# The rotary angles of a two-layer transformer kernel: one row loaded and spread by TensorE, and the lists of the engines anew

**Profile.** How to read it: one execution, slowest core, us unless ns; L and a number is a source line. 1 busy time by engine, 2 the same in 40 slices (tenths; PEclk the granted TensorE clock), 3 DMA queues, 4 the chain that set the end, 5 groups by cost and what they waited for, 6 DMA issues and landing times. The chain is left out here.

```text
span 206.9 us, 2862 instructions; the slowest of 8 cores (202.9 to 206.9 us)
## 1 busy us (share of the span) xinstructions
PE 167.3 (81%) x816; PEld 110.8 (54%) x816; DVE 170.5 (82%) x343; ACT 143.7 (69%) x374; POOL 31.6 (15%) x55
## 2 busy tenths in 40 slices
PE   0578992599897829779796799899997998989755
PEld 0425340224254514457474478788864678868544
DVE  0736989999999999999999739947689999859990
ACT  2457959847758823395779789979999986535352
POOL 4102150000004220033200340033030101100000
PEclk9999699589999997999999999999999999999996
DMA  4799400000000000000000000000000000000101
GB/s 93 118 236 278 163 2 0 0 3 0 0 0 0 3 0 0 2 2 0 0 0 0 3 0 0 2 3 3 0 0 3 0 2 0 0 3 2 51 24 30
DMA packets 7264, 5.30 MB, mean 26 GB/s; under 512 B 1232, under 2 KB 6480, under 8 KB 7248
## 3 DMA queue, kind: packets, MB, share of 16 engines
q1 hardware_dynamic: 7248, 5.11, 9.7%
HBM read 4.58 MB, written 0.52 MB: 25 GB/s over the span
## 5 line engine op out<-in xcount | busy, mean ns | idle before, releaser
L1323 PE MATMUL ps<-wguT,hqcol 128*128 128x352 f32 x64 | 22.9, 491 | 1.1 <-ACT hqcol L764 1.1
L1895 DVE TENSOR_TENSOR_SCAN state<-beta,outer 128x512 f32<-128x512 f32 x16 | 18.4, 1200 | 0.0
L1710 DVE SCALAR_TENSOR_TENSOR hid<-hidcol,hid 128x704 f32<-128x704 f32 (+2 forms) x22 | 17.5, 794 | 0.7 <-ACT hidcol L581 0.2
L1323 PEld LDWEIGHTS ps<-wguT,hqcol 128*128 128x128 f32 x64 | 12.5, 204 | 7.5 <-issue 3.8
L1243 PE MATMUL ps<-hcol,wb_rep 128*128 128x512 f32 x8 | 7.5, 1094 | 6.5 <-ACT hcol L642 6.5
L456 POOL TENSOR_TENSOR rstd_of_z<-squares_z,minus_half 128x2 f32<-128x2 f32 x4 | 4.5, 1132 | 47.2 <-ACT zn L630 47.2
L771 ACT ACTIVATE th<-ps 128x352 f32<-128x352 f32 x16 | 7.3, 465 | 4.3 <-PE ps L1323 4.3
L1300 PE MATMUL ps<-enter_and_gained_centers,x_and_x_columns 128*128 128x256 f32 x32 | 9.2, 389 | 1.2 <-ACT ucol L642 0.8
L1970 DVE TENSOR_TENSOR hid<-th,ps 128x352 f32<-128x352 f32 x16 | 8.0, 516 | 2.2 <-ACT th L771 1.8
L456 POOL TENSOR_TENSOR rstd_of_f<-squares_f,minus_half 128x2 f32<-128x2 f32 x8 | 5.9, 734 | 25.5 <-ACT hq L630 25.5
L1228 PE MATMUL ps<-rope,wqk 128*64 128x512 f32 x32 | 8.9, 677 | 0.8 <-DVE rope L1875 0.8
(11 more groups left out here) (270 smaller groups left out, 505.2 us busy)
## 6 DMA issues: line engine op xcount, KB each, us to landing
xa<-in_x SPq DMA_DIRECT2D x2, 256.0 KB, 6.2
const<-in_const SPq DMA_DIRECT2D x1, 512.0 KB, 7.0
state<-in_wmod SPq DMA_DIRECT2D x1, 384.0 KB, 9.0
out<-xa SPq DMA_DIRECT2D x3, 128.0 KB, 1.9
outer<-in_wqk SPq DMA_DIRECT2D x1, 256.0 KB, 4.2
state<-in_wmod SPq DMA_DIRECT2D x1, 256.0 KB, 7.3
ex<-in_w_gate_up SPq DMA_DIRECT2D x2, 128.0 KB, 5.8
hid<-in_w_gate_up SPq DMA_DIRECT2D x2, 128.0 KB, 4.2
```

Source lines behind the costliest of these rows:

```text
L1323: t_.matmul(bank(f"f{l}_{'gu'[g]}{t}", u)[:, 0:I_FF], hqcol[l][:, toks(u)][:, t * P:(t + 1) * P], wguT[:, l, g, :], start=True, stop=True) ...
L1710: return v.scalar_tensor_tensor(dst, mag, low, dst, ALU.max, (ALU.add, ALU.subtract)[part])
L1895: return v.tensor_tensor_scan(state[:, m, c, :], beta[:, m, :], src, 0.0, ALU.mult, ALU.add)
```

**Old kernel.**

- time, 3 runs: 210.23 us median (207.65 to 219.4)
- the profiled execution: 208.69 us, span of the slowest core 206.9 us
- spans of the 8 cores: 202.9 to 206.9 us
- busy share: PE 81%, DVE 82%, ACT 69%, POOL 15%
- granted TensorE clock, mean of the core: 0.958
- DMA: 5.30 MB, nearly all in the first 26 us

**Task.**

```python
h = layernorm(x) * (1 + ca) + sa                  # ca, sa: modulation, silu(c) @ wmod
q, k, v = h @ Wq.T, h @ Wk.T, h @ Wv.T            # 32 heads of 4
cos, sin = cos(t * inv_freq), sin(t * inv_freq)   # 2 frequencies, 256 tokens: 4 x 256 numbers
rope(u) = [u1 * cos - u2 * sin, u1 * sin + u2 * cos]
phi_q, phi_k = elu(rope(q)) + 1, elu(rope(k)) + 1
S = S * beta + phi_k * v;  K = K * beta + phi_k   # a recurrence over the tokens
y = sum_m mix_m * (phi_q . S) / (phi_q . K + eps)
x = x + ga * layernorm(x_in + y @ Wout.T + bout)
x = x + gb * down(silu(gate(h2)) * up(h2))        # h2 = layernorm(x) * (1 + cb) + sb, operands in blocks
# layer 2: an RWKV time mix and channel mix, then again a feed-forward part
```

**Patch.** The load of the 128-row table goes. One row of it (4 KB) is loaded as the second transfer of the queue, into partition 0 of `qshare`, a tile that is first used later. TensorE multiplies a row of ones by it in two matmuls of 512 columns, which puts it into all 128 partitions of PSUM, and ScalarE copies it from there into the old place. The centring matrix is loaded after the second pair's input and has a semaphore of its own. The lists of all four engines and the map of PSUM banks are made anew.

```diff
+        angle_row = qshare[0:1, :, :].rearrange("p m t -> p (m t)")
...
             sp.dma_start(cT[:, :, :], a["cT"]).then_inc(s_cond, 16)
+            angles_at = CONST_AT["angles"][0]
+            sp.dma_start(angle_row, a["const"][0:1, angles_at:]).then_inc(s_turn, 16)
             sp.dma_start(x_of_pair(0), x_v[0, :, :, :]).then_inc(s_x[0], 16)
...
-            sp.dma_start(center, a["const"][:, P:2 * P]).then_inc(s_ident, 16)
...
-            angles_at = CONST_AT["angles"][0]
-            sp.dma_start(const[:, angles_at:], a["const"][:, angles_at:]).then_inc(s_turn, 16)
             sp.dma_start(x_of_pair(1), x_v[1, :, :, :]).then_inc(s_x[1], 16)
+            sp.dma_start(center, a["const"][:, P:2 * P]).then_inc(s_center, 16)
...
+            def angles_out(k):
+                act.wait_ge(s_angle_mm, k + 1)
+                s.activation(cst("angles")[:, k * TOK:(k + 1) * TOK], bank("m_angle", k), ACT.Copy).then_inc(s_angle, 1)
...
+            def spread_angles(k):
+                pe.wait_ge(s_turn, 16)
+                pe.wait_ge(s_set_pool, POOL_SETUP)
+                t_.matmul(bank("m_angle", k), ones[0:1, :], angle_row[:, k * TOK:(k + 1) * TOK], start=True, stop=True).then_inc(s_angle_mm, 1)
...
             def a2x(i, q):
-                dve.wait_ge(s_turn, 16)
+                dve.wait_ge(s_angle, 2)
```

TensorE's list, its start:

```diff
+            spread_angles(0)
+            spread_angles(1)
+            pe.wait_ge(s_angle, 1)
             first_modulation()
             turn_x0(0)
             a1(0)
             a3b(0, 0)
             a3b(0, 1)
-            pe.wait_ge(s_bm_th, 1)
             a3m(0)
+            pe.wait_ge(s_x0c, 1)
             a2(0, 0)
+            modulations(0)
```

ScalarE's, its start:

```diff
             condition()
+            angles_out(0)
+            angles_out(1)
+            first_modulation()
             repeat_value(0)
-            first_modulation()
             repeat_value(1)
```

VectorE's, its start:

```diff
+            a1s(1, 0)
             a2x(0, 0)
             a2x(0, 1)
-            a1s(1, 0)
             a1s(1, 1)
             a1s(1, 2)
+            weight_scales(0, 0, 0)
+            weight_scales(0, 0, 1)
+            weight_scales(0, 0, 2)
+            weight_scales(0, 0, 3)
+            weight_scales(0, 1, 0)
+            weight_scales(0, 1, 1)
+            weight_scales(0, 1, 2)
+            weight_scales(0, 1, 3)
             a2p(0, 0)
+            center_output()
             scales(0)
+            gates()
+            round_weights(0, 0, 0)
```

More of the change, by code:

```diff
@@ L95, in before @@
         eng.wait_ge(sem, (turn - copies + 1) * per_turn)
[L98 to L102, removed]
[4 rows of a table removed]
-        2, 12, 2), "f1_x": (10, 12, 8), "f1_xt": (4, 10), "m_b": (10, 10), "m_g": (12, 2), "mod": (6, 10), "mod_a":
-        (6,), "w_d0": (8, 4), "w_d1": (0, 12), "w_d2": (14, 0), "w_g": (6, 12), "w_u": (4, 6), "x2_rows": (0, 2, 0, 8)}
+BANK = {"a_b0": (10, 4), "a_b1": (6, 10), "a_den": (6, 2), "a_fk": (4, 0), "a_fq": (6, 4), "a_mix": (14, 4), "a_n": (6, 8),
+        "a_nT": (6, 10), "a_s0": (2, 10), "a_s1": (8, 0), "a_v0": (0, 8), "a_v1": (8, 12), "a_x0T": (4, 14), "a_x1":
+        (10, 8, 10, 14), "a_z": (6, 12, 2, 14), "a_zT": (8, 14, 6, 12), "c_f0": (8, 4, 6, 8), "c_f1": (2, 12, 8, 2),
+        "c_fr": (4, 10, 14, 14), "c_g": (12, 8, 12, 2), "c_k": (2, 14, 4, 0), "c_mT": (14, 14, 0, 14), "c_nT": (10, 4,
+        10, 2), "c_r": (0, 14, 10, 8), "c_row": (12, 2, 2, 14), "c_v": (2, 10, 4, 10), "c_vk": (14, 14, 0, 0), "c_x":
[4 rows of a table added]
+        "f1_x": (6, 2, 0), "f1_xt": (8, 2), "m_angle": (0, 14), "m_b": (4, 0), "m_g": (0, 10), "mod": (12, 14),
+        "mod_a": (0,), "w_d0": (4, 12), "w_d1": (12, 4), "w_d2": (0, 12), "w_g": (8, 4), "w_u": (2, 0), "x2_rows": (6,
+        8, 6, 14)}
 def build(nc, a, out):
@@ L497, in _ @@
             power_a0(0)
+            mixed_weights(0)
+            pad_hidden(0)
             power_a0(1)
             shift_a0()
-            mixed_weights(0)
             mixed_weights(1)
-            pad_hidden(0)
             mixed_weights(2)
+            mixed_weights(3)
+            halve_values()
             power_z0(0)
@@ L606, in diagonals @@
                     act.wait_ge(s_gates, 4)
-                act.wait_ge(s_ident, 32)
+                act.wait_ge(s_ident, 16)
                 if l == 1 and k == 2:
@@ L916, in _ @@
             condition()
+            angles_out(0)
+            angles_out(1)
+            first_modulation()
             repeat_value(0)
-            first_modulation()
             repeat_value(1)
             repeat_beta()
-            x0_columns(0)
             a1(0, 0)
             a1(0, 1)
+            x0_columns(0)
+            a1b(0)
             a3(0, 0)
             a3s(0, 0)
+            a3(0, 1)
             a3c(0, 0)
-            a3(0, 1)
-            a1b(0)
+            a3s(0, 1)
+            a3m(0)
             a2(0, 0)
-            a3s(0, 1)
             modulations(0)
+            weight_magnitudes(0, 0)
+            modulations(1)
+            a3t(0)
             a3c(0, 1)
-            modulations(1)
-            x0_columns(1)
+            weight_magnitudes(0, 1)
             decay()
+            a1n()
+            a2(0, 1)
             diagonals(0, 0)
[L937 to L942, removed]
             diagonals(0, 1)
             diagonals(0, 2)
+            x0_columns(1)
+            a1(1, 0)
+            gained_out(0, 0)
+            a1(1, 1)
             diagonals(1, 0)
-            weight_magnitudes(0, 0)
-            diagonals(1, 1)
             gained_out(0, 1)
-            diagonals(1, 2)
-            a1(1, 1)
             table(EXP_LOG)
             a5(0)
-            weight_magnitudes(0, 1)
-            a2(1, 0)
+            diagonals(1, 1)
+            diagonals(1, 2)
             table(EXP)
@@ L957, in _ @@
             a3(1, 1)
+            a3s(1, 0)
+            a2(1, 0)
             a2(1, 1)
             weights_out(0, 0)
-            a3s(1, 0)
             gained_out(1, 0)
+            weights_out(0, 1)
+            a3c(1, 0)
             a3s(1, 1)
-            a3c(1, 0)
-            weights_out(0, 1)
+            weights_out(0, 2)
+            a3c(1, 1)
+            gained_out(1, 1)
             a3m(1)
-            a3c(1, 1)
             a5y(0)
-            weights_out(0, 2)
+            weights_out(0, 3)
             a3t(1)
             a6s(0)
-            gained_out(1, 1)
             a6s(1)
             a6n(0)
-            a1b(1)
+            weights_out(0, 4)
             a7(0)
             a6n(1)
-            weights_out(0, 3)
-            weights_out(0, 4)
+            a1b(1)
             b1v(0, 0)
@@ L990, in _ @@
             a5y(1)
+            b4(0, 0)
             a6s(2)
-            b4(0, 0)
             a6s(3)
@@ L1000, in _ @@
             b5(0, 0)
+            weight_magnitudes(1, 1)
             b1v(0, 2)
@@ L1024, in _ @@
             c3(0)
+            c4(0, 2)
             c4(0, 3)
@@ L1032, in _ @@
             c1v(1)
+            c5s(0)
             b4(0, 2)
-            c5s(0)
             c1(1)
@@ L1043, in _ @@
             b3(0, 3, 0)
-            b3(0, 3, 1)
             c6h(0)
             c6(0, 0)
+            b3(0, 3, 1)
             c6(0, 1)
@@ L1049, in _ @@
             c4(1, 1)
+            c4(1, 2)
             c3(1)
@@ L1052, in _ @@
             c4e(1, 0)
-            c4(1, 2)
+            weights_out(1, 1)
             c4(1, 3)
             c4e(1, 1)
+            b5(0, 2)
             b4(0, 3)
-            b5(0, 2)
-            weights_out(1, 1)
+            b6c(0, 2)
             c4l(1)
-            b6c(0, 2)
             c1v(2)
@@ L1063, in _ @@
             b5(0, 3)
+            c1(2)
             b1v(1, 0)
             c5m(1)
-            c1(2)
             b6c(0, 3)
@@ L1074, in _ @@
             c6(1, 0)
+            c6(1, 1)
             c2(2)
-            c6(1, 1)
             table(EXP)
@@ L1086, in _ @@
             c4e(2, 1)
-            weights_out(1, 2)
+            c3(2)
             c2s(3)
             b1v(1, 1)
-            c3(2)
+            weights_out(1, 2)
             c2n(3)
-            weights_out(1, 3)
             table(SILU)
             b3(1, 0, 0)
+            weights_out(1, 3)
+            b1(1, 1)
             c2(3)
-            b1(1, 1)
             b3(1, 0, 1)
@@ L1115, in _ @@
             c3(3)
+            c6h(2)
             b3(1, 1, 0)
-            c6h(2)
+            b3(1, 1, 1)
             c6(2, 0)
-            b3(1, 1, 1)
             c6(2, 1)
@@ L1136, in _ @@
             b5(1, 1)
+            b6c(1, 0)
             b1(1, 3)
-            b6c(1, 0)
             b4(1, 2)
@@ L1194, in gained @@
                 pe.wait_ge(s_diag, 3 * l + k + 1)
+                if k == 0:
+                    pe.wait_ge(s_center, 16)
                 t_.matmul(bank(("m_g", "m_b")[k], l), (center, ones[:, :])[k], diag[l][k].rearrange("p u h -> p (u h)"),
                           start=True, stop=True).then_inc(s_gained_mm, 1)
+            def spread_angles(k):
+                pe.wait_ge(s_turn, 16)
```

(235 more changed lines are left out.)

25 lines of the change are left out of this document (3 added, 22 removed), and 8 rows, old and new, of the table BANK.

**After the run.** New time over old: 1.0102, so slower.

| | before | after |
|---|---|---|
| runs | 20 | 20 |
| median of all runs | 214.75 us (207.04 to 221.27) | 209.88 us (209.41 to 223.71) |
| median of the undisturbed runs | 207.8 us | 209.8 us |
| after to before | | 1.0102, 95% interval 1.0087 to 1.0117 |
| profiled execution: time, span of the slowest core | 208.69, 206.9 us | 209.49, 207.7 us |

The kernel became slower by 1.0%, about 2 us. The ratio compares undisturbed executions; the medians of all runs do not, since about half of the runs of before have one die some per cent late, and only one of the runs after has.

A forecast was written before the change was run, and what follows sets the result against it. It took the input queue to bound the start: 3.4 less 0.45, about 3.0 us gained, plus 0.5 for the filled wait, about as much lost in the middle; from a base between 208.7 and 210.2 to 206.5 us, range 203.0 to 210.5.

The forecast's parts named there:

- the sign of the load's effect: At the start: the new load was to make the kernel faster, the product with the angles starting some 3.0 us earlier.
- The queue bounds the start: At the start: the input queue is the limit; about 508 KB less on it lands later weights about 2 us earlier.
- the 3.4 us wait for the table is on the path: VectorE idles 3.38 us for the 512 KB table before the product with the angles; removing this gains about 3.0 us.
- The extra issue costs 0.45 us on the path: At the start: one more issue ahead of x delays x, its statistics and hcol by about 0.45 us.
- Spread and copies are free: At the start: two matmuls and two copies fall into time TensorE and ScalarE wait for x, costing nothing.
- The scales of the weights fill VectorE's wait for the exponentials: Ahead of the first phi: weight scales may fill VectorE's 1.9 us wait for the exponentials; 0.5 us more gain allowed.
- the prediction's way to the other side: VectorE waits for the last down weights and the middle starves ScalarE: 214.5 us; slower by over 2% given 0.13.
- The order behind is worth about 0.5 us either way: In the middle, ScalarE and VectorE both full: list order decides; about 0.5 us lost, as much as the filled wait gains.
- The lower clock: In the middle: the reordered lists starve ScalarE at a clock of 0.80; part of the 214.5 us case.
- the prediction's adverse case: Start's gain spent and 4 us lost through late down weights and a starved ScalarE: 214.5 us; over 2% slower given 0.13.

**Why the prediction was wrong.**

It forecast 206.5 us, 1 to 2% faster; the kernel became 1.0% slower (ratio 1.0102, 1.0087 to 1.0117). That the measured 209.9 us lies inside the stated range (203.0 to 210.5) is luck of the base: the sum started from about 209.5 us, and the undisturbed runs of the kernel before have a median of 207.8. The main cause, measured: the new load gains 0.3% (0.1 to 0.5%), and the new lists lose 1.3%, about half of it in their first 68 us (0.85% with the early lists new and the late ones old) and half behind (0.72% the other way round; each uncertain by about 0.4%). Which exchange in the lists does it is not shown. The prediction had the sign of the load's effect, sized it five times too large because it took the wrong engine for the limit of the start, and left the lists at 0.5 us.

**The queue bounds the start; the 3.4 us wait for the table is on the path.** This is the step that failed first. The prediction took a wait of VectorE on a DMA for the length of the path. With the new load and the old lists the wait is gone, the product with the angles begins 1.6 us earlier (mean of the cores), and `phi`, the next thing that needs it, not at all (19.5 against 19.2 us), since TensorE works through gate products and mix, 3.75 and 1.12 us, that hang on the normalised columns and stand ahead in its list. In this run TensorE was busy in all 13 us from 13 to 26 us (slowest core). VectorE's wait for `phi` grew by 1.9 of the 2.2 us that its wait for the table lost. Measured gain: 0.6 us, not 3.0. That the order hid the table was shown from the other side: with the product for `phi` moved ahead of the second gate product, the same load is worth 2.8 us (ratio to the kernel before 0.9993 with it, 1.0128 without). There TensorE idled 2.33 us for the product with the angles, and its second gate product then took 2.08 us instead of 1.27.

A second error lies in the same term: 3.4 us is the wait of the slowest core. Two other cores of the kernel before, 0 and 7:

```profile
12.35 2.36 DVE L1875 TENSOR_TENSOR rope<-hcol,const 128x1024 f32<-128x1024 f32 x2 [1.38 <-DMA const<-in_const]
```

```profile
12.20 2.36 DVE L1875 TENSOR_TENSOR rope<-hcol,const 128x1024 f32<-128x1024 f32 x2 [0.72 <-DMA const<-in_const]
```

The mean over the eight is 2.2. In the kernel after, the statistics of the second pair stand ahead of the product too, so that its mean start fell by only 0.9 us, from 13.2 to 12.3.

**The extra issue costs 0.45 us on the path.** About right: the first normalisation began 0.3 us later after the change and 0.6 later with the new load and the old lists (mean of the cores).

**Spread and copies are free.** Only in some of the cores. The two matmuls take 3.75 us of TensorE's time, as much as the four instructions of the gate products, and they start when the row has landed, between 2.8 and 4.3 us. Where the input came soon behind the row, the turning of the normalised input had to wait behind these matmuls and the products next in the list. Core 7 of the kernel after, whose VectorE began the normalisation at 8.15 us:

```profile
4.28 3.78 PE L1214 MATMUL ps<-qshare,ones 1*128 1x512 f32 x4 [4.28 <-DMA qshare<-in_const]
...
9.75 1.06 PE L1236 MATMUL ps<-const,norm 128*128 128x128 f32 x4
```

In the kernel before this turning began 0.5 us after the normalisation in every core; after the change it was later in four of the eight, by up to 1.1 us. The mean is 0.2 us: small, but a cost that the prediction put at nothing. With the new load and the old lists it did not show in any core.

**The scales of the weights fill VectorE's wait for the exponentials.** They do, and VectorE waits ahead of them instead: 3.49 us in the slowest core, 2.9 on average, for the last weights. It was the first half of the prediction's way to the other side, and it occurred, but taking it away gained nothing. With the scales put back behind `phi`, `phi` came 2.8 us earlier and the kernel was slower still (212.77 us, ratio 1.0179 to the kernel before against 1.0102). That run lengthened another wait, see the clock below, so it does not settle what this one costs. The early lists as a whole cost 1.7 us; which of their exchanges does it stays open. With the new early lists and the old late ones, up to 68 us VectorE shows 0.3 us more idle time and 0.6 us more for the same stages (mean of the cores, against the old lists with the new load); the rest comes behind, most of it within 5 us.

**The order behind is worth about 0.5 us either way.** Mis-sized, and the sign of the whole turned on it. The late lists, where stages only change places with their neighbours (and waits of TensorE and PSUM banks with them), cost 1.5 us: 1.0 us more idle time of VectorE and 0.4 us more for the same stages. They add no new long wait; the longest one, for the scale of the second layer's feed-forward input, grew from 2.7 to 3.4 us. The Trainium skill, page TensorE: Matmul & The Clock Gate, section "Architectural detail: the array is 16× 32×32, not 1× 128×128", says that VectorE and ScalarE take their queue strictly in order. By that rule a stage whose input is late holds all behind it; the traces agree: in the run with the new load, the old lists and the product for `phi` moved ahead, the scan stood behind a modulation stage of 0.17 us that waited 1.40 us for ScalarE, and began 0.07 us after it.

**The lower clock.** It was part of the prediction's adverse case, with a ScalarE that starves in the middle; ScalarE was busy 6.98 of the 10 us from 30 to 40 us after the change and 9.97 before (slowest cores). The mean granted clock did fall, from 0.966 to 0.950. In the slowest core after:

```profile
24.70:28.30 3.60, 0.60 (x6) 0.36 (x4) 3.60 (x10) 2.38 (x6) 3.43 (x5) 0.97 0.00 0
28.30:34.00 5.70, 4.67 (x8) 1.89 (x8) 5.70 (x8) 5.70 (x18) 4.71 (x5) 0.50 0.01 1
```

TensorE was busy 0.60 of 3.60 us, while its list waited for `outer` of VectorE, and the next 5.7 us ran at 0.50. The Trainium skill, page TensorE: Matmul & The Clock Gate, section "What's actually happening", has the two levels as 1.2 and 2.4 GHz; the 0.50 and 1.00 here agree. The wait for `outer` belongs to the new early lists: TensorE's has a `pe.wait_ge(s_outer, 1)` ahead of the turning of the second pair's normalised input and a `pe.wait_ge(s_outer, 2)` behind it (`outer` is VectorE's product of `phi` and the values), the old one has neither. Together these waits are 3.0 us after the change (mean of the cores), 3.3 with only the early lists new, 5.2 with the scales put back behind `phi`, and nothing with the old early lists; the granted clock from 20 to 68 us was 0.89 with only the early lists new and 0.93 with the new load and the old lists (slowest cores). This makes it the nearest candidate for what the early lists lose; it was not tried by itself. The clock does not explain the late lists: with only these new its mean was 0.968, above that of before, and they still cost 1.5 us.

**What to carry to other kernels.**

A wait of the fullest engine on a DMA is worth what the next wait in its list leaves of it: before pricing its removal, look at what the other engines' lists put ahead of the consumer of that result, and at the wait in all cores, not only in the slowest. A load and the order around it are one decision; here the same load was worth 0.6 or 2.8 us. When a change also reorders whole lists, time the load and the lists apart: small exchanges of neighbours cost more here (1.5 us) than the load gained (0.6 us), and taking away the most visible new wait (3.5 us for the weights) made the kernel slower.

**What was not expected of the hardware.**

- A matmul with one row of weights took as long as one with 128. The spread of one row, 1x128 weights on 512 columns, took 3.75 us for four matmul instructions (kernel after); the gate products with 128x128 weights on 512 columns took 3.75 us for four (new load, old lists). From the start of the second to that of the third and on to the fourth was 0.85 us each in both, in every core. The row of the spread:

```profile
2.78 3.75 PE L1214 MATMUL ps<-qshare,ones 1*128 1x512 f32 x4 [2.78 <-DMA qshare<-in_const]
```

- The clock column of the profile is no proof in the first stretch. It says 1.00 from the start to 22 us, but the two instructions of the first gate product took 2.05 us at 11.0 us and those of the second, of the same shape, 1.27 at 17.7, in the same core (new load, product for `phi` moved ahead).
- The landing of one transfer differed by 2 us between cores: the table, issued at 7.30 us in both, landed 4.9 us later in one core of before and 7.0 in another, in the same execution (times from each core's own first instruction).
